# Separate three-deep buffers for the weight tiles, a per-tile choice of engine, and a new order of the prologue and of the steady slot

### What does this kernel compute?

```python
def _L0_xattn_ref(token_states, set_states, desc_router, W_q, b_q, token_to_sets):
    q = jnp.einsum('bsd,ed->bse', token_states, W_q) + b_q
    scores = jnp.einsum('bse,ne->bsn', q, desc_router) * scale
    ...
    scores = jnp.where(mask[None, :, :], scores, neg_inf)
    topk_vals, topk_idx = jax.lax.top_k(scores, TOPK)          # TOPK = 2
    ...
    weights = jax.nn.softmax(scores, axis=-1)
    return jnp.einsum('bsn,bnd->bsd', weights, set_states)

def _L0_ffn_ref(x, weight):
    ...
    xd = _per_token_dequant(x.reshape(-1, IN))    # amax per 128 columns, to float8_e4m3 and back
    wd = _per_block_dequant(weight)               # amax per 128x128 block, to float8_e4m3 and back
    out = jnp.matmul(xd, wd.T).astype(jnp.bfloat16)
    return out.reshape(B, S, -1)
x = x + jnp.tanh(g_xattn[0]) * _L0_xattn_ref(_layernorm(x, axis=-1), ctx_2048, L0_xattn_desc_router, L0_xattn_W_q, L0_xattn_b_q, itok_Sx4_0_63)
x = x + jnp.tanh(g_ffn[0]) * _L0_ffn_ref(_layernorm(x, axis=-1), L0_ffn_weight)
```

### Which lines change?

The weight tiles get buffers of their own, `ec_w`, `qb_w`, `hi_w`, `lo_w`, each a ring of three (`R3`). A table `W_ON` says for each weight tile which engine does each step; semaphores are made per step and engine. Against before, VectorE takes five magic adds, four more rounds and two scale-downs and gives up six low parts; ScalarE takes two more scale-downs; GpSimd has three magic adds, three rounds and six low parts. The output buffer `ob` shares memory with `fold_rows`. The loads and all five queues of the prologue are in a new order. In the steady slot VectorE now does magic and round for tile k-2 at the start of slot k instead of for k-1 at its end, statistics run one tile further ahead, and TensorE turns the choice of tile k right before it is used.

```diff
@@ -105,7 +105,9 @@
         bq_rows = sb("bq_rows", [KB, P], F32)
         r_t = sb("r_t", [P, KB, N], F32)
         bq_cols = sb("bq_cols", [P, KB], F32)
-        fold_rows = sb("fold_rows", [P, D], F32)
+        scratch = sb("scratch", [P, D], F32)
+        fold_rows = scratch
+        ob = scratch[:].bitcast(BF16).rearrange("p (r d) -> p r d", r=2)
...
@@ -137,6 +139,10 @@
         xt = sb("xt", [P, R2, KB, P], F32)
         hi = sb("hi", [P, R2, D], F16)
         lo = sb("lo", [P, R2, D], F16)
+        ec_w = sb("ec_w", [P, R3, D], U16)
+        qb_w = sb("qb_w", [P, R3, D], BF16)
+        hi_w = sb("hi_w", [P, R3, D], F16)
+        lo_w = sb("lo_w", [P, R3, D], F16)
         st1 = sb("st1", [P, R2, NH, 6], F32)
         mv1 = sb("mv1", [P, R2, 2], F32)
...
@@ -216,16 +221,24 @@
         wup_done = sem("wup_done")
         wdown_done = sem("wdown_done")
 
-        w_v_done = sem("w_v_done")
+        W_ON = {
+            "up": ("act", "act", "act", "act", "act", "act", "act", "act"),
+            "magic": ("dve", "dve", "dve", "dve", "dve", "dve", "dve", "dve"),
+            "add": ("dve", "dve", "pool", "pool", "dve", "dve", "dve", "pool"),
+            "round": ("dve", "dve", "dve", "pool", "pool", "pool", "dve", "dve"),
+            "down": ("dve", "act", "act", "act", "act", "act", "dve", "act"),
+            "high": ("act", "act", "act", "act", "act", "act", "act", "act"),
+            "low": ("pool", "pool", "pool", "pool", "dve", "dve", "pool", "pool"),
+        }
+        w_sems = {(step, on): sem(f"w_{step}_{on}") for step in W_ON for on in sorted(set(W_ON[step]))}
+
+        def w_done(step, w):
+
+            on = W_ON[step][w]
+            return w_sems[step, on], W_ON[step][:w + 1].count(on)
         w_e_done = sem("w_e_done")
-        w_c_done = sem("w_c_done")
-        w_t_done = sem("w_t_done")
-        w_q_done = sem("w_q_done")
-        w_xd_done = [sem(f"w_xd_done{odd}") for odd in range(2)]
-        w_hi_done = sem("w_hi_done")
-        w_lo_done = sem("w_lo_done")
-        w_ht_turned = [sem(f"w_ht_turned{odd}") for odd in range(2)]
-        w_lt_turned = [sem(f"w_lt_turned{odd}") for odd in range(2)]
+        w_ht_turned = [sem(f"w_ht_turned{r}") for r in range(R3)]
+        w_lt_turned = [sem(f"w_lt_turned{r}") for r in range(R3)]
 
         x_loaded = [sem(f"x_loaded{r}") for r in range(R4)]
...
@@ -332,15 +347,47 @@
         def w_cols(w):
             return slice(w * KB, (w + 1) * KB)
...
-        def round_weight(eng, w):
-
-            eng.wait_ge(w_t_done, w + 1)
-            if w:
-                eng.wait_ge(w_q_done, w)
-            if w >= R2:
-                eng.wait_ge(w_xd_done[w % 2], w // 2)
-            eng.tensor_tensor(qb[:, w % R2, :], w_rows[:, w, :], ec[:, w % R2, :].bitcast(BF16),
-                              ALU.subtract).then_inc(w_q_done, 1)
+        def w_scale_up_on(eng, w):
+
+            eng.wait_ge(wup_done, group_of(w) + 1)
+            eng.tensor_tensor(blocks(w_rows[:, w, :]), blocks(w_rows[:, w, :]), wide(w_up[:, w_cols(w)]),
+                              ALU.mult).then_inc(w_done("up", w)[0], 1)
+
+        def w_add_magic_on(eng, w):
+
+            eng.wait_ge(*w_done("magic", w))
+            eng.tensor_tensor(w_rows[:, w, :], w_rows[:, w, :], ec_w[:, w % R3, :].bitcast(BF16),
+                              ALU.add).then_inc(w_done("add", w)[0], 1)
+
+        def w_rounded_on(eng, w):
+
+            eng.wait_ge(*w_done("add", w))
+            if w >= R3:
+                eng.wait_ge(*w_done("down", w - R3))
+            eng.tensor_tensor(qb_w[:, w % R3, :], w_rows[:, w, :], ec_w[:, w % R3, :].bitcast(BF16),
+                              ALU.subtract).then_inc(w_done("round", w)[0], 1)
+
+        def w_dequantise_on(eng, w):
+
+            eng.wait_ge(wdown_done, w // HB + 1)
+            eng.wait_ge(*w_done("round", w))
+            eng.tensor_tensor(blocks(w_rows[:, w, :]), blocks(qb_w[:, w % R3, :]), wide(w_down[:, w_cols(w)]),
+                              ALU.mult).then_inc(w_done("down", w)[0], 1)
+
+        def wait_for_high(eng, w):
+
+            eng.wait_ge(*w_done("down", w))
+            if w >= R3:
+                wait_w_turned(eng, w_ht_turned, w - R3)
+                eng.wait_ge(*w_done("low", w - R3))
+
+        def w_low_on(eng, w):
+
+            eng.wait_ge(*w_done("high", w))
+            if w >= R3:
+                wait_w_turned(eng, w_lt_turned, w - R3)
+            eng.tensor_tensor(lo_w[:, w % R3, :], w_rows[:, w, :], hi_w[:, w % R3, :],
+                              ALU.subtract).then_inc(w_done("low", w)[0], 1)
 
...
@@ -430,40 +470,58 @@
 
 
 
+            load_w(0)
+            load_x(first(0))
+            load_w(1)
+            load_w(2)
+            load_x(first(1))
+            load_w(3)
+            load_wq(0)
+            load_wq(1)
+            load_wq(2)
+            load_wq(3)
+            load_x(first(2))
+            load_w(4)
+            load_w(5)
+            load_w(6)
+            load_x(first(3))
+            turn_w_high(0)
+            load_sets(0)
+            load_w(7)
+            load_sets(1)
+            turn_w_high(1)
             turn_w_low(0)
-            turn_w_high(0)
             turn_w_low(1)
...
@@ -560,48 +611,41 @@
 
 
             mask()
-            w_add_magic(0)
-            w_rounded(0)
-            w_add_magic(1)
-            w_dequantise(0)
-            w_rounded(1)
-            w_add_magic(2)
-            w_rounded(2)
+            w_add_pool(2)
+            w_low_pool(0)
+            w_add_pool(3)
             rstd_x(first(0))
-            w_add_magic(3)
-            w_rounded(3)
+            w_round_pool(3)
             rstd_x(first(1))
+            w_low_pool(1)
+            w_low_pool(2)
+            w_round_pool(4)
             rstd_x(first(2))
-            w_dequantise(2)
-            w_add_magic(4)
-            w_rounded(4)
-            w_add_magic(5)
-            w_dequantise(4)
-            w_add_magic(6)
-            w_rounded(6)
+            rstd_x(first(3))
+            w_round_pool(5)
+            w_add_pool(7)
             rstd_x1(first(0))
-            w_add_magic(7)
-            w_dequantise(6)
-            w_rounded(7)
+            w_low_pool(3)
             add_magic(first(0))
             rstd_x1(first(1))
             dequantise(first(0))
+            w_low_pool(6)
+            w_low_pool(7)
+            rstd_x(first(4))
             add_magic(first(1))
-            rstd_x(first(3))
             dequantise(first(1))
             rstd_x1(first(2))
             add_magic(first(2))
-            rstd_x(first(4))
             dequantise(first(2))
             gated_sum(first(0))
 
             def slot(k, live):
                 if live(-1):
                     rstd_x1(k.plus(-1))
-                    add_magic(k.plus(-1))
                 if live(1):
                     rstd_x(k.plus(1))
                 if live(-1):
+                    add_magic(k.plus(-1))
                     dequantise(k.plus(-1))
                 if live(-3):
                     gated_sum(k.plus(-3))
...
             gated(first(0))
 
             def slot(k, live):
@@ -808,8 +847,6 @@
                     squares(k.plus(-1))
                 if live(-2):
                     high(k.plus(-2))
-                if live(1):
-                    x_cols(k.plus(1))
                 if live(0):
                     exp_second(k)
                 if live(-1):
@@ -819,6 +856,8 @@
                 if live(-3):
                     layer_half(k.plus(-3), 0)
                     layer_half(k.plus(-3), 1)
+                if live(2):
+                    x_cols(k.plus(2))
                 if live(1):
                     scores_rows(k.plus(1))
                 if live(-3):
...
-            turn_choice(first(4))
 
             def slot(k, live):
                 if live(1):
                     scores(k.plus(1))
                 if live(0):
-                    mix_sets(k)
+                    turn_choice(k)
                 if live(2):
                     turn_x(k.plus(2))
+                if live(0):
+                    mix_sets(k)
+                if live(-2):
+                    layer(k.plus(-2), 0, 0)
                 if live(1):
                     turn_scores(k.plus(1))
                 if live(-2):
-                    layer(k.plus(-2), 0, 0)
                     layer(k.plus(-2), 1, 0)
                     layer(k.plus(-2), 0, 1)
                     layer(k.plus(-2), 1, 1)
                     layer(k.plus(-2), 0, 2)
-                if live(1):
-                    turn_choice(k.plus(1))
-                if live(-2):
                     layer(k.plus(-2), 1, 2)
 
             slots(pe, slot)
...
@@ -1253,97 +1289,100 @@
 
 
             largest(0)
+            x_stats(first(0))
             largest(1)
             block_maxima(0)
+            block_scales(0)
             largest(2)
-            block_scales(0)
             largest(3)
+            w_magic(0)
             block_maxima(1)
```

(245 more changed lines are left out.)

71 lines of the change are left out of this document (33 added, 38 removed).

### What does the profiler show before the change?

How to read it: one execution, slowest core, us unless ns; L and a number is a source line. 1 busy time by engine, 2 the same in 40 slices (tenths; PEclk the granted TensorE clock), 3 DMA queues, 4 the chain that set the end, 5 groups by cost and what they waited for, 6 DMA issues and landing times.

```text
span 521.7 us, 8336 instructions
## 1 busy us (share of the span) xinstructions
PE 467.9 (90%) x2580; PEld 239.7 (46%) x2580; DVE 393.9 (76%) x930; ACT 344.7 (66%) x718; POOL 320.1 (61%) x196
## 2 busy tenths in 40 slices
PE   2874421999999999999999999999999999999996
PEld 1362321444555555555555555544554555454442
DVE  4778997887788777777787777777877777777531
ACT  1567858577777776666666666777676776776641
POOL 6667875365666666666666666565556656666541
PEclk9965565999999999999999999999999999999999
DMA  8990526836555444444544444544544344432342
GB/s 291 409 248 13 114 55 125 180 95 100 130 100 117 107 107 118 110 111 117 121 121 121 121 121 121 121 121 121 121 119 111 107 101 101 127 77 61 94 113 80
DMA packets 97782, 64.47 MB, mean 124 GB/s; under 512 B 86812, under 2 KB 86820, under 8 KB 97764
## 3 DMA queue, kind: packets, MB, share of 16 engines
q1 hardware_dynamic: 96624, 63.98, 49.2%
q10 hardware_dynamic: 1140, 0.28, 0.3%
HBM read 26.50 MB, written 16.78 MB: 83 GB/s over the span
## 4 chain that ended last, share of the span: by engine, by line
PE 86%; DVE 5%; ACT 2%; issue 2%; DMA 2%; POOL 1%; DVEq 0%; SPq 0%; ACTq 0%; POOLq 0%
PE psF L958 64%; PE psM L942 6%; PE psG L913 6%; PE psX L902 6%; PE psF L889 2%; DMA w_rows<-in_L_ffn_weight 1%; ACT xv L618 1%; DVE ec L1089 1%; PE psM L862 1%; PE psM L931 1%; PE psS L923 1%; POOL qb L342 1%; DVE up L1214 0%; DVE w_amax L1051 0%; DVEq L1129 0%
## 5 line engine op out<-in xcount | busy, mean ns | idle before, releaser
L958 PE MATMUL psF<-wt,late 128*128 128x512 f16 x1536 | 339.7, 379 | 0.0
L958 PEld LDWEIGHTS psF<-wt,late 128*128 128x128 f16 x1536 | 150.1, 98 | 172.4 <-issue 2.4
L534 POOL TENSOR_TENSOR xv<-xv,ec 128x1024 f32<-128x1024 f32 x32 | 68.1, 2129 | 151.2 <-DVE ec L1226 151.2
L618 ACT ACTIVATE xv<-xv,up 128x128 f32<-128x128 f32 x256 | 78.0, 388 | 6.6 <-DVE up L1214 6.6
L547 POOL TENSOR_TENSOR late<-late 128x1024 f32<-128x1024 f32 x31 | 73.1, 2359 | 4.8 <-ACT late L714 4.8
L703 ACT ACTIVATE ob<-psF,pow 128x512 bf16<-128x512 f32 x64 | 43.7, 684 | 38.0 <-PE psF L958 38.0
L913 PE MATMUL psG<-xt,fold 128*64 128x128 f32 x512 | 38.5, 298 | 31.7 <-ACT xt L648 31.7
L676 ACT ACTIVATE xv<-late,negm 128x1024 f32<-128x1024 f32 x32 | 36.8, 1149 | 44.9 <-DVE negm L1187 44.9
L540 POOL TENSOR_TENSOR xv<-qb,down 128x1024 f32<-128x1024 bf16 x32 | 61.5, 1921 | 4.3 <-DVE qb L1236 4.3
L1182 DVE SCALAR_TENSOR_TENSOR late<-psM,prob,xs 128x1024 f32<-128x1024 f32 x32 | 41.0, 1282 | 19.6 <-PE psM L942 18.5
L913 PEld LDWEIGHTS psG<-xt,fold 128*64 128x64 f32 x512 | 30.2, 147 | 47.0 <-ACT xt L648 35.7
(11 more groups left out here) (94 smaller groups left out, 487.9 us busy)
## 6 DMA issues: line engine op xcount, KB each, us to landing
xs<-in_x SPq DMA_DIRECT2D x32, 512.0 KB, 4.6
out_x<-late SPq DMA_DIRECT2D x31, 512.0 KB, 5.3
w_rows<-in_L_ffn_weight SPq DMA_DIRECT2D x8, 512.0 KB, 11.8
late<-in_L_xattn_W_q SPq DMA_DIRECT2D x4, 1024.0 KB, 13.2
sets<-in_ctx SPq DMA_DIRECT2D x2, 512.0 KB, 18.0
late<-hi SPq DMA_TRANSPOSE x32, 3.1
late<-lo SPq DMA_TRANSPOSE x32, 5.1
out_x<-late SPq DMA_DIRECT2D x2, 256.0 KB, 2.0
```

The costliest lines, as they stand in the source:

```text
L534: pool.tensor_tensor(xv[:, r, :], xv[:, r, :], ec[:, r, :].bitcast(BF16), ALU.add).then_inc(t_done, 1)
L618: ins = act.activation(dst[:, fs], src[:, fs], ACT.Copy, scale=cols[:, f:f + 1])
L958: mm = pe.matmul(psF[h][:], rows[:, r, k, :], wt[:, w, k, h * HALF:(h + 1) * HALF], start=(part == 0 and k == 0), stop=(part == 2 and k == ...
```

### How long did it take before?

| | before |
|---|---|
| time, median of 3 | 526.01 us |
| profiled execution, its own time | 523.53 us |
| span of the profile | 521.7 us |
| TensorE matmul busy | 467.9 us, 90% of the span |
| VectorE / ScalarE / GpSimd busy | 393.9 / 344.7 / 320.1 us |
| first weight product of tile 0 on TensorE | at 93.59 us |
| one slot, magic (L1223) at 305.16 us to the next at 318.84 us | 13.68 us |

### What was predicted before the run?

The prediction took TensorE to bound the kernel from about 100 us, with VectorE, ScalarE and GpSimd about nine tenths busy before that. Its sum was 526 - 7 (prologue) + 2 (slots) = 521 us, range 511 to 530 us.

### Faster or slower?

New time over old: 0.9902, so faster.

The changed kernel takes 521.16 us (median of 6 runs, 519.80 to 522.06) against 526.05 us of the kernel before in 6 runs (524.64 to 527.99). The ratio is 0.9902, with a 95% interval of 0.9878 to 0.9926: 4.9 us faster.

The account below looks back on a forecast made before the run.

Parts of the forecast that it names:

- The start of the product: Prologue: the first weight product would start at about 87 us, 7 us gained.
- about 6 us more work for VectorE and 4.9 us more for ScalarE: Prologue: the new table adds this work, VectorE's from adds, rounds and scale-downs less low parts, ScalarE's from two scale-downs.
- waits and stretched steps taken out: Prologue: three buffers and the new order should remove waits and stretching; no separate size given, 7 us gained net.
- three-deep buffers: Prologue: three buffers, together with the new order, should take out waits; no size of their own given.
- ScalarE's idle time: Prologue: some 17 us idle between 12 and 89 us, named among the waits that could be taken out.
- the stretched steps: Prologue: VectorE steps lengthened beside GpSimd, such as a scale of 8 columns taking 2.10 us instead of 0.23.
- The slot: Steady loop: the new order makes a slot 13.75 us against TensorE's 13.68, costing 2 us over 28 slots.
- the ring: Steady slot: chain from VectorE's magic through GpSimd's add, round, scales and scale-up to the next magic, put at 13.75 us.
- TensorE's slot: Steady loop: TensorE's time for one slot, put at 13.68 us, level with the 13.75 us ring.
- The sum: Whole kernel: 526 us, less 7 us at the first product, plus 2 us over 28 slots, gives 521 us.

### Why was the prediction right, and where a step of it failed?

**The main cause.** The kernel is 4.9 us faster because VectorE is held up less by GpSimd in the prologue. Up to the first weight product, VectorE's steps are stretched by 7.3 us in all instead of 17.3, as the new table of engines and the new order leave GpSimd 46.2 us of work there instead of 65.3. VectorE's own work rises from 59.1 to 64.3 us, its idle time falls from 17.1 to 14.9 us, and the first product starts at 86.5 us instead of 93.5. Two runs show that the stretch and not the amount of VectorE's own work decides. With seven GpSimd operations added that nothing waits for, where GpSimd stood idle, VectorE's stretch is 16.6 us, the first product comes 6.1 us later than in the changed kernel, and the time is 528.11 us, where the kernel before, timed beside it, took 527.29: the gain is gone. With five adds put back on GpSimd, VectorE has 6.5 us less of its own work, but the stretch is 17.0 us, its idle time 1.4 us longer, and the time 525.32 us against the same 527.29: over half of the gain is gone.

Part of the gain may be GpSimd's own steps: in the chain of waits of the kernel before, three of them stand on the path themselves from 62.6 to 68.7 us (1.95, 2.99 and 1.06 us), and in that of the changed kernel none from 12 us up to the first product. No run separates this part from the rest.

A step on 8 columns that usually takes 0.12 to 0.23 us ends, when stretched, together with the 1.9 or 2.1 us operation of GpSimd that began close to it, from 0.23 us before it to 0.02 us after it. By the Trainium skill, page "SBUF — State Buffer", section "SBUF: two separate sides", VectorE (in a mode that uses two ports, or with two operands in SBUF against a GpSimd operation that reads SBUF) and GpSimd hold a shared pair of ports one at a time, each for its whole instruction. By that rule, the trace agrees: three such steps end at 70.85, 72.71 and 74.78 us, and GpSimd's operations at 70.82, 72.68 and 74.76. The reciprocal between them, 0.20 us long, was not held.

**The start of the product.** The prediction put it at 87 us, 7 us earlier, from two causes: about 6 us more work for VectorE and 4.9 us more for ScalarE, against waits and stretched steps taken out. It measured 86.5 us, with 5.2 us more for VectorE and 4.0 us more for ScalarE. The direction of both terms held. What it credited to three-deep buffers did not: the buffers alone, in the kernel before, gave 526.63 us against 526.51. Whether the new order needs the third buffer was not tried. ScalarE's idle time, which the prediction named first, was 22 us between 12 and 89 us, not 17, and was not shown to matter; the stretched steps, named second, were the gain, 10 us of them where the prediction left the size open.

**The slot.** The prediction had the ring of magic, GpSimd's add, rounding, scales and scale-up on VectorE and ScalarE at 13.75 us (its terms add up to 13.74), level with TensorE, and added 2 us to the time for 28 slots. That step failed in its cause. While VectorE was still catching up, from 112 to 261 us, its slots averaged 13.52 us, so the ring was 0.23 us shorter than summed and sets nothing. With the slot of before on the new prologue VectorE's slots were 13.07 to 13.43 us from 110 to 203 us: the new order did lengthen the ring, but not up to TensorE's slot. The slot is 13.79 us by TensorE itself: the turn of the choice takes 0.165 us from start to start between the scores and the turn of x, where it took 0.109 us between two products, and the turn of x takes 0.967 us instead of 0.929. Why a turn costs more in one place than in another stays open. With TensorE's small steps alone put back as they were, the slot is 13.68 us again. The prediction took TensorE's slot as fixed because its list of steps is the same; the order of the list cost 0.106 us a slot, 2.55 us over 24 slots. With the old slot of all engines on the new prologue the kernel takes 517.81 us.

**The sum.** 526 - 7 + 2 = 521 us against 521.16 measured, but the terms only fit the trace in part, and the near hit is in part luck. In the traces the lead is 7.1 us at the first product, 5.0 at tile 4 and 2.3 at the end of the span. Most of the 2.1 us lost before tile 4 is the first 40 products: 10.48 us, where 40 take 8.80 us in a steady slot. TensorE had been idle for 2.0 us, waiting for the transposed tile 0, and the granted clock was 0.50 from 88 to 90 us, the lower of its two levels (1.2 GHz), and 1.00 again from 91 us; before, TensorE turned scores and choices and mixed the sets from 89.4 right up to 93.5 us, and the clock was 1.00 from 93 us on. The prediction had no term for that. The sum probably fitted because the profiled execution of the kernel before was a quick one (523.53 us, where 13 others took 524.66 to 528.33). The start typical of the kernel before probably lies later than 93.5 us: with the buffers alone, equal in time, it was 96.35 us in an execution of 526.51 us. With that start the sum is 9.9 - 2.1 - 2.6 = 5.2 us, an estimate, near the measured 4.9. It rests on one profiled execution.

### What carries over to other kernels?

Where VectorE is the busy engine, count its steps that grow beside GpSimd before counting its work: giving it 5 us more of its own work paid here, because 10 us of stretch went away with the GpSimd work. A short step of VectorE can cost as much as the GpSimd operation that began before it, so chains of tiny steps belong where GpSimd is idle. On the engine that bounds a steady loop the order of small steps is worth measuring even when their list does not change, and a new order of loads must be judged together with the queue that waits for them: with the loads alone put back in the old order, the new queue of VectorE stood for 21.60 us and the kernel took 538.97 us.

### What did the runs show that was not expected?

The spread of the kernel before, 524.66 to 528.33 us, may come from the same sharing. In the two traces below, of the kernel before and of the same kernel with the buffers alone, an operation on 32 columns begins within 0.1 us of a GpSimd operation. First the kernel before, where VectorE's began first; then the other, where GpSimd's did:

```profile
40.25 0.23 DVE L1060 TENSOR_SCALAR blk_diag<-ident,blk_amax 32x32 f32<-32x32 f32 x1
...
40.35 2.14 POOL L342 TENSOR_TENSOR qb<-w_rows,ec 128x1024 bf16<-128x1024 f32 x1
```

```profile
40.53 2.13 POOL L367 TENSOR_TENSOR qb_w<-w_rows,ec_w 128x1024 bf16<-128x1024 f32 x1
40.61 2.09 DVE L1106 TENSOR_SCALAR blk_diag<-ident,blk_amax 32x32 f32<-32x32 f32 x1
```

A shift of 0.2 us in who came first costs 1.86 us on VectorE (2.09 against 0.23), and it stands in most of the 2.8 us between the two first products. That other executions of the kernel before differ in this place was not seen, since one of each was traced.

GpSimd pays too: the reciprocal root of one column takes it 0.55 us while VectorE is idle. In the steady slots of the kernel before, where one of the two per tile ran beside VectorE's rounding, that one took 1.60 us.
